# A decoder layer in one kernel: the first four feed-forward slots on the counts of 30 of 32 steps, the last step's late works between them

**Profile.** One profiled execution on the slowest core, in us unless ns is written; L12 is line 12 of the kernel. 1 busy time (PEld: TensorE's weight loads), 2 busy tenths in 40 slices (PEclk: granted clock), 3 DMA queues, 4 the chain that ended last, 5 costly groups with the idle time before them and its releaser, 6 DMA issues. The chain is left out here.

```text
span 2213.1 us, 62106 instructions
## 1 busy us (share of the span) xinstructions
PE 2036.6 (92%) x20437; PEld 1811.5 (82%) x20437; DVE 1886.9 (85%) x4479; ACT 1597.8 (72%) x4363; POOL 1150.2 (52%) x1215
## 2 busy tenths in 40 slices
PE   2469999999999999999999999999999939999997
PEld 1268888888788888888888888888888838888886
DVE  3889999999899999999999999999987527888886
ACT  4867777777777787777777777777776337777775
POOL 1244554455455455555545555555544125777777
PEclk8579999999999999999999999999999969999999
DMA  8889998899988877788877778877863034444440
GB/s 216 151 141 143 167 159 135 126 186 169 195 137 134 133 137 128 122 127 130 128 124 127 127 132 146 134 133 131 129 115 68 6 140 146 142 145 147 145 146 20
DMA packets 710912, 297.21 MB, mean 134 GB/s; under 512 B 566094, under 2 KB 685392, under 8 KB 706256
## 3 DMA queue, kind: packets, MB, share of 16 engines
q1 hardware_dynamic: 698928, 269.68, 67.3%
q0 software_dynamic: 6432, 16.92, 2.5%
q10 hardware_dynamic: 5376, 8.39, 1.4%
HBM read 163.36 MB, written 65.20 MB: 103 GB/s over the span
## 5 line engine op out<-in xcount | busy, mean ns | idle before, releaser
L1315 PE MATMUL outp<-weights,hTh 128*128 128x256 f16 x4096 | 745.2, 274 | 25.1 <-DVE acc L1634 24.6
L1296 PE MATMUL hid<-x1Th,weights 128*128 128x256 f16 x4096 | 690.8, 273 | 3.6 <-DVE hTl L1623 2.9
L1315 PE MATMUL outp<-weights,hTl 128*128 128x256 f16 x2048 | 561.6, 274 | 0.0
L1296 PE MATMUL hid<-x1Tl,weights 128*128 128x256 f16 x2048 | 558.7, 273 | 0.1
L1315 PEld LDWEIGHTS outp<-weights,hTh 128*128 128x128 f16 x4096 | 401.7, 98 | 80.5 <-issue 32.7
L1115 ACT ACTIVATE hTh<-hid 128x512 f16<-128x512 f32 x512 | 302.4, 591 | 227.4 <-PE hid L1296 161.7
L1296 PEld LDWEIGHTS hid<-x1Th,weights 128*128 128x128 f16 x4096 | 395.7, 98 | 52.8 <-DVE hTl L1623 4.6
L1082 ACT ACTIVATE prob<-prob,neg_max 128x128 f32<-128x128 f32 x1024 | 394.7, 388 | 0.4 <-DVE row_inv L1588 0.3
L1623 DVE SCALAR_TENSOR_TENSOR hTl<-hid,hTh 128x512 f16<-128x512 f32 x512 | 345.1, 678 | 35.7 <-ACT hTh L1115 34.5
L882 POOL TENSOR_TENSOR weights<-prob,weights 128x1024 f16<-128x1024 f32 x128 | 273.8, 2139 | 116.0 <-ACT weights L1089 114.6
L1598 DVE SCALAR_TENSOR_TENSOR gate_junk<-tokT,ctxT 128x128 f32<-128x128 int32 x512 | 270.6, 580 | 0.0
(11 more groups left out here) (190 smaller groups left out, 4051.4 us busy)
## 6 DMA issues: line engine op xcount, KB each, us to landing
qkT<-qk_scratch SPq DMA_DIRECT2D x384, 128.0 KB
weights<-w_pairs SPq DMA_DIRECT2D x35, 1024.0 KB, 4.7
qk_scratch<-parts SPq DMA_DIRECT2D x96, 256.0 KB
qkT<-sorted_rows SPq DMA_DIRECT2D x35, 260.0 KB, 4.7
x_sb<-in_x SPq DMA_DIRECT2D x32, 256.0 KB
v_scratch<-v_tok SPq DMA_DIRECT2D x64, 128.0 KB, 3.1
v_h<-v_scratch SPq DMA_DIRECT2D x64, 128.0 KB, 2.3
attn_scratch<-attn_h SPq DMA_DIRECT2D x64, 128.0 KB, 2.5
```

What stands on the lines that cost most here:

```text
L1296: mm = pe.matmul(hid[n % 2][:, c * T:(c + 1) * T], pin(w, k, first), x1T[v][:, k, :], start=(m == 0), stop=(m == len(terms) - 1))
L1315: mm = pe.matmul(outp[n % 2][:, 0:D], hT[w][:, e % 2, c, j * P:(j + 1) * P], second("pout", v, e * C1 + c), start=(m == 0), stop=(m == len ...
```

**Timings so far.**

| what | value |
|---|---|
| time, median of 3 runs | 2223.3 us (2215.09, 2223.3, 7561.49) |
| profiled execution, its span | 2214.82 us, 2213.1 us |
| TensorE (PE) busy | 92% |
| VectorE (DVE) busy | 85% |
| ScalarE (ACT) busy | 72% |
| GpSimd (POOL) busy | 52% |
| mean granted TensorE clock | 0.965 |

**Task.**

```python
x = _layernorm(x + attn(x))            # (64, 128, 256), 16 heads
x = _layernorm(x + xattn(x))           # 8 experts 256 -> 512 -> 256, summed with gates
# feed-forward: one of 4 experts for each token
logits = x @ W_router                  # (8192, 4)
expert_idx = jnp.argmax(logits, axis=-1)
h = gelu(x @ W1[expert_idx] + b1[expert_idx])      # 256 -> 1024
y = h @ Wo + bo + x                    # 1024 -> 256
out = _layernorm(_layer_norm(y, ln_gamma, ln_beta))
```

**Patch.** The last step's late works leave the pipeline. A first table from the counts of 30 steps (only full tiles of 256 rows) gives slots 0 to 3; they need the scatters of 30 steps only. The full table gives the other 31 slots and leaves out the rows already taken. The last step's late works, the pads and the full table stand between the works of slots 0 and 1. Slot 0 takes another buffer for its hidden layer than before (the two are exchanged).

```diff
+FIRST_SLOTS = 4
+LAST_WORKS = ("x2_stats", "x2_aggr", "x2_root", "x2_norm", "logits", "choose", "rank", "place", "scatter")
...
-        return not isinstance(it, int) or 0 <= step_of(eng, it, key) < STEPS
+        return not isinstance(it, int) or 0 <= step_of(eng, it, key) < STEPS - (key[0] in LAST_WORKS)
...
-        gT = [[h[:, :, :, :].rearrange("p a c t -> p (a c) t") for h in hT], gT_second]
+        gT = [gT_second, [h[:, :, :, :].rearrange("p a c t -> p (a c) t") for h in hT]]
...   SyncE, behind the pipeline
-            pad_regions()
             for b in range(2):
                 sp.wait_ge(w1_stored[b], 16 * WPARTS["w1"] // 2)
-            sp.wait_ge(padded, 16 * (E2 + 1))
-            sp.wait_ge(row_scattered, 16 * TILES * STEPS)
+            sp.wait_ge(first_steps, FIRST_TABLE_STEPS)
+            sp.wait_ge(row_scattered, 16 * TILES * (STEPS - 2))
+
+            sp.wait_ge(scores_done, 2 * TILES * STEPS)
+            sp.wait_ge(q_turned, 2 * TILES * STEPS)
+            for i in range(FIRST_SLOTS):
+                if i == 2:
+                    for n in range(2):
+                        sp.wait_ge(P_turned[n], 32 * TILES * STEPS)
+                if i == 3:
+                    sp.wait_ge(turned["PV"], 2 * TILES * STEPS)
+                load_slot(i, first_expert[0:1, i:i + 1], first_start[0:1, i:i + 1])
+            pad_regions()
             sp.wait_ge(table_steps, TABLE_STEPS)
-            for i in range(SLOTS):
-                load_slot(i)
+            for i in range(FIRST_SLOTS, SLOTS):
+                if i == FIRST_SLOTS:
+                    sp.wait_ge(padded, 16 * (E2 + 1))
+                    sp.wait_ge(row_scattered, 16 * TILES * STEPS)
+                n = i - FIRST_SLOTS
+                load_slot(i, slot_expert[0:1, n:n + 1], slot_start[0:1, n:n + 1])
...   GpSimd, feed-forward
+            piece("x2_root", 0, 0, STEPS - 1)
             for i in range(SLOTS + 3):
...
+                if i == 0:
+                    piece("logits", 0, 0, STEPS - 1)
+                    piece("logits", 1, 0, STEPS - 1)
+                if i == 1:
+                    piece("scatter", 0, 0, STEPS - 1)
...   ScalarE, feed-forward
                 if i < SLOTS:
                     gelu(i, 1)
+                if i == 0:
+                    piece("x2_norm", 0, 0, STEPS - 1)
                 if i + 1 < SLOTS:
                     x2_hi(i + 1)
                 if i < SLOTS:
                     gelu(i, 2)
+                if i == 0:
+                    piece("logits", 0, 0, STEPS - 1)
+                if i < SLOTS:
                     gelu(i, 3)
+                if i == 0:
+                    piece("logits", 1, 0, STEPS - 1)
...   TensorE, feed-forward (rank() holds the matmuls of the work "rank", unchanged)
+            def last_rank(i):
+                pe.wait_ge(choice_steps, STEPS * 5)
+
+                pe.wait_ge(x2T_lo, i + 1)
+                rank(small_of(("rank", 0, 0))).then_inc(turned["rank"], 1)
...
+            RANK_BEHIND = 2 - USE["rank", 0, 0] % 2
+            RANK_BEFORE = RANK_BEHIND + 2
+            pe.wait_ge(pv_summed, 2 * TILES * STEPS)
+            pe.wait_ge(x1T_lo, STEPS)
+            pe.wait_ge(place_steps, (STEPS - 1) * 5)
+            x2_turn(0)
             pe.wait_ge(h_lo, STEPS * HIDDEN)
-            pe.wait_ge(place_steps, STEPS * 5)
-            pe.wait_ge(o_summed, STEPS * OUTPUTS)
-            x2_turn(0)
             for i in range(SLOTS + 1):
                 for q in range(QUADS):
                     if i < SLOTS:
                         ffn(i, q)
                     if q == 1 and i + 1 < SLOTS:
                         x2_turn(i + 1)
+                    if i == 1 and q == 2:
+                        last_rank(RANK_BEHIND)
+                    if i == 1 and q == 0:
+                        pe.wait_ge(o_summed, STEPS * OUTPUTS)
                     if i > 0:
                         ffn_out(i - 1, q % TILES, q // TILES)
...   VectorE, pipeline
                     place(s, n)
+                    if it_is(s, STEPS - 3) and n == 4:
+                        first_table()
...
+            def first_table():
...   a copy of slot_table for slots 0 to 3, about 20 small operations
+                dve.tensor_scalar(first_int[:, :], first_int[:, :], 8, None, ALU.arith_shift_right).then_inc(first_steps, 1)
...   VectorE, feed-forward
-            slot_table()
             x2_lo(0)
+            piece("x2_stats", 0, 0, STEPS - 1)
+            piece("x2_aggr", 0, 0, STEPS - 1)
             for i in range(SLOTS + 2):
...
                     g_rest(i, 0)
+                if i == 1:
+                    for step in range(5):
+                        choose(STEPS - 1, step)
...
                     g_rest(i, 2)
+                if i == 1:
+                    for step in range(5):
+                        place(STEPS - 1, step)
                 if 1 <= i <= SLOTS:
                     y_sum(i - 1, 0)
                 if i < SLOTS:
                     g_rest(i, 3)
+                if i == 1:
+                    slot_table(0)
                 if 1 <= i <= SLOTS:
                     y_sum(i - 1, 1)
+                if i == 1:
+                    slot_table(1)
```

More of the change, by code:

```diff
@@ L239 @@
 QUADS = C2 // 2
-TABLE_STEPS = 17
+FIRST_SLOTS = 4
+LAST_WORKS = ("x2_stats", "x2_aggr", "x2_root", "x2_norm", "logits", "choose", "rank", "place", "scatter")
+FIRST_TABLE_STEPS = 17
+TABLE_STEPS = 19
 WCHUNK = 1024
@@ L418, in decoder_layer @@
         tiles_cum = sb("tiles_cum", [1, E2 - 1])
-        past = sb("past", [1, E2 - 1, SLOTS])
-        past_shift = sb("past_shift", [1, E2 - 1, SLOTS])
+        past = sb("past", [1, E2 - 1, SLOTS - FIRST_SLOTS])
+        past_shift = sb("past_shift", [1, E2 - 1, SLOTS - FIRST_SLOTS])
         shift = sb("shift", [1, E2 - 1])
-        shifted = sb("shifted", [1, SLOTS])
-        slot_row = sb("slot_row", [1, SLOTS])
+        shifted = sb("shifted", [1, SLOTS - FIRST_SLOTS])
+        slot_row = sb("slot_row", [1, SLOTS - FIRST_SLOTS])
         row_limit = sb("row_limit", [1, 1])
-        slot_past = sb("slot_past", [1, SLOTS])
-        slot_expert = sb("slot_expert", [1, SLOTS], I32)
-        slot_start = sb("slot_start", [1, SLOTS], I32)
+        slot_past = sb("slot_past", [1, SLOTS - FIRST_SLOTS])
+        slot_expert = sb("slot_expert", [1, SLOTS - FIRST_SLOTS], I32)
+        slot_start = sb("slot_start", [1, SLOTS - FIRST_SLOTS], I32)
+        first_count = sb("first_count", [1, E2])
+        first_int = sb("first_int", [1, E2], I32)
+        first_tiles = sb("first_tiles", [1, E2])
+        first_cum = sb("first_cum", [1, E2 - 1])
+        first_past = sb("first_past", [1, E2 - 1, FIRST_SLOTS])
+        first_past_shift = sb("first_past_shift", [1, E2 - 1, FIRST_SLOTS])
+        first_shift = sb("first_shift", [1, E2 - 1])
+        first_shifted = sb("first_shifted", [1, FIRST_SLOTS])
+        first_expert_sum = sb("first_expert_sum", [1, FIRST_SLOTS])
+        first_expert = sb("first_expert", [1, FIRST_SLOTS], I32)
+        first_start = sb("first_start", [1, FIRST_SLOTS], I32)
+        taken = sb("taken", [1, E2 - 1])
+        taken_rows = sb("taken_rows", [1, E2 - 1])
+        own_rows = sb("own_rows", [1, E2])
         pad_start = sb("pad_start", [1, E2], I32)
@@ L531, in decoder_layer @@
         row_scattered = sem("row_scattered")
+        first_steps = sem("first_steps")
         table_steps = sem("table_steps")
@@ L782, in pad_regions, with load_slot @@
                                      pad_row[:, None, :].to_broadcast([P, TILES, ROW])).then_inc(padded, 16)
-            def load_slot(i):
+            def load_slot(i, expert_of, start_of):
                 b = i % WBUF
-                expert = sp.value_load(slot_expert[0:1, i:i + 1], min_val=0, max_val=E2 - 1)
-                start = sp.value_load(slot_start[0:1, i:i + 1], min_val=0, max_val=E2 * REGION - T)
+                expert = sp.value_load(expert_of, min_val=0, max_val=E2 - 1)
+                start = sp.value_load(start_of, min_val=0, max_val=E2 * REGION - T)
                 wait(sp, ffn_done, QUADS * (i - WBUF + 1))
@@ L859, in minus, with piece @@
                 pool.tensor_scalar(minus_mean[k][:, :], mv[k][:, :, 0], -1.0, None, ALU.mult).then_inc(n_minus[k], 1)
+            def piece(name, j, n, s):
+                if name == "x_scale" and n == 3:
+                    wait(pool, x_scale_steps, s * 5 + 4)
+                    pool.tensor_tensor(x_sb[:, :, :], x_sb[:, :, :],
+                                       x_inv[:, :, None].to_broadcast([P, TILES, D]), ALU.mult).then_inc(x_scaled, 1)
+                if name == "attn":
+                    wait(pool, sums_inverted, s * 2 * TILES + 2 * j + n + 1)
+                    wait(pool, pv_summed, s * 2 * TILES + 2 * j + n + 1)
+                    wait(pool, attn_stored, (s * TILES + j) * 16)
+                    pool.sem_inc(settled, 1)
+                    pool.tensor_tensor(attn_h[:, 8 * n:8 * n + 8, :], pv[:, n, :, :],
```

(198 more changed lines are left out.)

**Forecast.** TensorE sets the end, with slots 0 and 1 bound by ScalarE; 30 us gained less about 4 us stall nets 26 us from a base of 2214.8 to 2223.3 us: 2192 us expected, 2181 to 2206 with 8 in 10.

**After the run.** Change in run time: -1.1%.

The changed kernel takes 2196.5 us (median of 2196.34, 2192.87, 2199.92 and 2196.66), the kernel before 2224.45 us with one more run (median of 2215.09, 7561.49, 2223.3 and 2225.61). Its run of 7561.49 us is no fast run and is left out of the comparison: the other three average 2221.3 us, the changed kernel's four 2196.4 us, which is a ratio of 0.9888 (95% interval 0.9852 to 0.9924), some 25 us less. The profiled execution took 2196.34 us.

A forecast was written before the change was run, and what follows sets the result against it.

The forecast's parts named there:

- The two waits leave TensorE's path: Between attention and feed-forward: 14.7 us for the last one-hot choice and 17.2 us for slot 0's rows vanish, 32 us in all.
- With the late works in them, slots 0 and 1 are bound by ScalarE: Ramp: about 1.75 us per quarter slot, 15 us for two slots, moved works on top; slot 2 near 1802, 30 us gained.
- the second product's time: Moved router sums in the ramp: the second four of eight also wait for a product of 2.34 us.
- Slot 4's rows come late and give 4 us back: At slot 4: rows placed by 1820, TensorE wants to turn them near 1816, a stall of about 4 us.
- the strongest way to slower: In-order queues chain late works to slots' works; slot 4's rows land some 35 us late, TensorE idles at lower clock: 2226 us.
- 30 less 4: Ramp up to slot 2 gains 30 us, slot 4's stall returns about 4 us: net gain 26 us.
- the base: Time before the change: from 2214.8 us of the profiled execution up to 2223.3 us of the median.

**Why the prediction was right.**

**The main cause.** TensorE no longer waits 14.7 us for the last step's expert choice and 17.2 us for slot 0's rows; it turns slot 0 in the moment the attention part ends. From there slot 2 starts 26.9 us later instead of 54.7: 27.9 us gained. Both halves of the change count: with the first slots on early counts but the last step's late works ahead of them, slot 2 started 38.8 us behind attention. So 15.9 us come from the early rows and 12.0 us from moving the late works. The second figure is a difference. Ahead of the slots the late works cost 18.2 us: 14.7 us of waiting for the choice, 0.3 for the rank, 1.3 for the placing, and 1.9 us more in the ramp that began at the lower clock (22.6 us from slot 0's turn to slot 2, against 20.7 us with no late works and no wait). Between the slots they cost 6.2 us.

**The two waits leave TensorE's path: right.** Neither is in the trace after.

**With the late works in them, slots 0 and 1 are bound by ScalarE: right, but put 2 us too short.** I put slot 2 some 25 us behind attention, it was 26.9. From 1787.56 to 1807.50 us ScalarE stood idle only for the 0.55 and 1.00 us before the two groups of router sums. A quarter of a slot costs it the 1.02 + 0.72 us that were expected. Leaving out the router sums alone gave 4.7 us, as forecast, leaving out all late works 6.2 us. The forecast named the second product's time, but as far as its sum can be followed gave it no price: GpSimd starts that product only when the first four sums have freed its buffer, and ScalarE waits. Behind it TensorE's rank, in its fixed order, waited 2.4 us for VectorE's low half of slot 2's rows.

**Slot 4's rows come late and give 4 us back: wrong.** The forecast had these rows 43 us behind attention's end (1820 against 1777), since they need the last step's placing, the pads and the complete table, and TensorE at them after 39 us. The rows came when forecast. The placing ended at 1809.1 us, 25 us behind attention (26 in the forecast), and SyncE issued the rows' load at 1822.57. This trace has no record of the landing; in the four kernels that have one it came 4.7 to 4.9 us behind the issue. SyncE's timeline of the kernel after, then the time to landing of this load without the router sums:

```profile
1822.57 0.38 SPq L817 DMA_DIRECT2D qkT<-sorted_rows  x1
```

```profile
DMA to landing us min/median/max: 4.9/4.9/4.9
```

By this the rows landed near 1827.4 (an estimate), 43 us behind attention. TensorE came to them at 1828.06, after 44 us and not 39, and so it did not wait. It was late because slot 2 began 1.9 us later than forecast and because VectorE then held it for another 2.2 us, in slot 3. That was close: the rows were 0.7 us ahead of it, and without those 2.2 us it would, by the same estimate, have waited some 1.5 us here. Rows that come 35 us late, which the forecast named as the strongest way to slower, were never near.

The 2.2 us are what is given back. VectorE's full table stands between its works of slots 1 and 2; behind it comes a pair of operations that takes 2.92 us instead of 0.88. VectorE's timeline of the kernel after, then GpSimd's:

```profile
1812.30 0.15 DVE L1813 CAST pad_start<-base 1x4 int32<-1x4 f32 x1
...
1816.00 0.23 DVE L1851 TENSOR_SCALAR slot_start<-slot_row,row_limit 1x31 int32<-1x31 f32 x1
...
1819.01 2.92 DVE L1889 SCALAR_TENSOR_TENSOR yy<-yy,rstd_n,prob 128x256 f32<-128x256 f32 x2 [0.22 <-POOL rstd_n L879]
...
1822.52 0.68 DVE L1857 TENSOR_TENSOR qkT<-small,qkT 128x512 f16<-128x512 f32 x1
...
1824.81 0.48 DVE L1872 SCALAR_TENSOR_TENSOR yy<-outp,down,yy 128x256 f32<-128x256 f32 x1
...
1829.17 0.88 DVE L1889 SCALAR_TENSOR_TENSOR yy<-yy,rstd_n,prob 128x256 f32<-128x256 f32 x2 [0.21 <-POOL rstd_n L879]
```

```profile
1818.96 1.27 POOL L987 TENSOR_TENSOR prob<-qkT,beta_r 128x512 f32<-128x512 f32 x1
1820.20 1.45 POOL L991 TENSOR_TENSOR yy<-qkT,bo_r 128x512 f32<-128x512 f32 x1
```

TensorE waits for two works that stand behind this pair in VectorE's order: 1.28 us for the low half of slot 3's rows (1822.52; the profile names no releaser, but it ends at 1823.20 and slot 3's first matmul, which needs it, starts at 1823.30), and 0.67 us for a sum of slot 1's output (1824.81). Every kernel with the table between the slots needs 383.3 or 383.4 us from slot 2 to the end, the one without 381.2.

The slow pair alone does not do it. The kernel before has one in the same work of slot 0 (the pair just ahead of that one), and TensorE does not wait behind it. VectorE's timeline of the kernel before, then GpSimd's:

```profile
1836.35 2.92 DVE L1765 SCALAR_TENSOR_TENSOR yy<-yy,mv_n,gamma_r 128x256 f32<-128x256 f32 x2
```

```profile
1836.19 1.38 POOL L950 TENSOR_TENSOR prob<-qkT,beta_r 128x512 f32<-128x512 f32 x1
1837.53 1.46 POOL L954 TENSOR_TENSOR yy<-qkT,bo_r 128x512 f32<-128x512 f32 x1
```

There the low half of slot 3's rows begins 8.7 us behind slot 2's start (1840.65 and 1831.95), in the kernel after 11.6 us. What is new ahead of it is the table, 3.9 us from its first operation to its last, with one of the slots' sums among them. Whether the table would cost nothing without the slow pair was not tried.

**The sum.** 30 less 4 was forecast, 27.9 less 2.2 was measured: both terms were 2 us too large, and the errors cancel, which is luck, the more so as the second term has another cause than the forecast gave it. The time was 2196.5 us where 2192 was forecast: the base was 2221.3 us and not the 2218 that the forecast comes from, and the gain by the times was 25 us and not 26.

**Attention's own time is not counted in it.** Its end differs by 6.8 us between the two traces, but three kernels with one and the same attention part ended it at 1776.6, 1778.5 and 1785.0 us. So 6.8 us lies within the spread of single executions; where that spread comes from stays open.

**What to carry to other kernels.**

Where a stage needs a result of all steps before it, look which of its works need only most of them: four slots that could run on 30 of 32 counts filled the time in which the last counts were made. The works that are moved are not free: in a ramp that one engine bounds they cost that engine's time, 6.2 us here, against the 18.2 us that they cost where they stood. A work that is moved also delays what stands behind it in its engine's order: the full table cost 2.2 us a slot later. And have the transfers under way before the wait begins: with them started at the end of attention 11.8 of the 25.7 us were lost again.

**What the runs showed of the hardware.**

A lower clock adds to a wait's price. When the first slots' loads were started only at the end of attention, TensorE waited 8.2 us for slot 0's rows; the granted clock of the 8 us that followed was 0.50, the lower of its two levels (1.2 GHz), the next 24 matmuls took 5.28 us instead of 2.78, and the loss was 11.8 us. The clock even fell a second time: after a stretch of 8 us in which TensorE was busy for 4.71 us, the next 8 us had a mean of 0.79. In the kernel after, three such stretches with 5.62, 5.23 and 4.45 us busy kept 1.00. These rows don't tell what divides the two cases.

Operations of VectorE with two operands in SBUF took longer while GpSimd worked: 2.92 us for a pair that took 0.88 us one slot later, beside two GpSimd operations of 1.27 and 1.45 us; in the kernel before, 2.92 us for such a pair beside 1.38 and 1.46 us. The Trainium skill's page "SBUF — State Buffer" (Who interferes with whom) says that such a VectorE instruction contends with a GpSimd instruction that reads SBUF; this trace agrees, with the 2 us beside it.
